# Normalised rows sent to slot order for the second routed FFN; its experts load them plainly and compute where results go

**Profiler page.** The page is one execution under the profiler, slowest core; times in us unless marked ns, Lnnn a source line. Parts: engine busy times, 40 slices in busy tenths (PEclk is TensorE's granted clock), DMA queues, the critical chain, the costliest instruction groups (busy, mean ns, idle before and its releaser), DMA issues.

```text
span 1227.0 us, 23266 instructions
## 1 busy us (share of the span) xinstructions
PE 885.6 (72%) x5434; PEld 767.8 (63%) x5434; DVE 774.1 (63%) x1915; ACT 606.0 (49%) x1570; POOL 771.9 (63%) x739
## 2 busy tenths in 40 slices
PE   3677207999999991258989877598788878888410
PEld 3555107999999991135566555587768767777410
DVE  4676406888888882446877764476566665666357
ACT  3333006888888881014433430376566565666321
POOL 1675766544444525774887577577777777777444
PEclk9888657999999996579989987799999999998665
DMA  9837006777777742332210030455444544553275
GB/s 336 298 121 234 1 7 189 246 233 235 241 237 229 238 152 87 94 93 76 82 39 1 19 89 1 122 189 164 157 159 152 168 157 153 176 159 109 95 289 194
DMA packets 102545, 184.55 MB, mean 150 GB/s; under 512 B 23894, under 2 KB 58088, under 8 KB 101470
## 3 DMA queue, kind: packets, MB, share of 16 engines
q1 hardware_dynamic: 70814, 131.26, 32.6%
q0 software_dynamic: 29568, 50.63, 13.8%
q10 hardware_dynamic: 2112, 2.10, 0.5%
HBM read 135.56 MB, written 61.93 MB: 161 GB/s over the span
## 4 chain that ended last, share of the span: by engine, by line
PE 38%; issue 18%; POOL 17%; DMA 13%; DVE 7%; SPq 2%; ACT 2%; POOLq 1%; DVEq 1%; ACTq 0%
PE bank L695 31%; POOL table L569 6%; DMA results<-y_sb,scatter_idx 5%; POOL x_sb L575 4%; PE bank L779 3%; POOL shared L641 3%; POOL results L580 3%; DMA x_sb<-xn_rows,gather_idx 3%; PE bank L796 3%; DVE x_res L1400 3%; SPq L495 2%; DMA table<-sent_entry,sent_idx 2%; DMA x_sb<-xn_rows,idx 1%; DMA xn_rows<-xn 1%; PE bank L709 1%
## 5 line engine op out<-in xcount | busy, mean ns | idle before, releaser
L575 POOL DMA_INDIRECT x_sb<-xn_rows,gather_idx x224 | 247.6, 1105 | 156.6 <-PE bank L779 83.6
L695 PE MATMUL bank<-wgu_sb,xT 128*128 128x352 f32 x1560 | 323.1, 344 | 7.0 <-DVE xT L1163 6.0
L695 PEld LDWEIGHTS bank<-wgu_sb,xT 128*128 128x128 f32 x1560 | 253.3, 195 | 12.8 <-DVE xT L1163 7.8
L695 PE MATMUL bank<-wd_sb,hT 88*128 88x256 f32 x1560 | 252.5, 298 | 0.5 <-DVE hT L1163 0.5
L569 POOL DMA_INDIRECT table<-sent_entry,sent_idx x192 | 204.4, 1065 | 62.8 <-issue 55.5
L695 PEld LDWEIGHTS bank<-wd_sb,hT 88*128 88x128 f32 x1560 | 204.3, 192 | 7.7 <-DVE hT L1163 3.7
L1163 DVE TENSOR_TENSOR xT<-bank,xT 128x256 fp32r<-128x256 f32 x260 | 109.4, 421 | 151.3 <-ACT xT L947 147.5
L947 ACT ACTIVATE y_sb<-bank 128x256 f32<-128x256 f32 x260 | 100.0, 385 | 175.3 <-DMA results<-y_sb,scatter_idx 113.2
L779 PE MATMUL bank<-ident,x_sb 128*128 128x128 f32 x520 | 106.3, 288 | 74.8 <-DMA x_sb<-xn_rows,gather_idx 46.5
L641 POOL DMA_INDIRECT shared<-y_rows,slot_idx x96 | 108.1, 1127 | 66.4 <-issue 28.6
L947 ACT ACTIVATE xT<-bank 128x256 fp32r<-128x256 f32 x260 | 98.7, 380 | 102.6 <-PE bank L779 101.2
(11 more groups left out here) (162 smaller groups left out, 1193.3 us busy)
## 6 DMA issues: line engine op xcount, KB each, us to landing
shared<-w_gu SPq DMA_DIRECT2D x132, 352.0 KB
shared<-w_d SPq DMA_DIRECT2D x132, 176.0 KB
y_rows<-y_sb SPq DMA_DIRECT2D x128, 128.0 KB
results<-shared SPq DMA_DIRECT2D x8, 1536.0 KB, 12.5
y_rows<-shared SPq DMA_DIRECT2D x5, 1536.0 KB
shared<-results SPq DMA_DIRECT2D x8, 768.0 KB, 7.7
xn_rows<-xn SPq DMA_DIRECT2D x8, 512.0 KB
x_sb<-xn_rows,gather_idx POOLq DMA_INDIRECT x224
```

The source lines that it names most:

```text
L575: nc.gpsimd.indirect_dma_start(out=dst, out_offset=None, in_=xn_rows[f], in_offset=bass.IndirectOffsetOnAxis(ap=idx_, axis=0), bounds_chec ...
L695: return nc.tensor.matmul(out_, lhsT, rhs, start=first, stop=last)
```

**Timings so far.**

| what | value |
|---|---|
| time, median of 3 | 1225.37 us (1221.9 to 1225.5) |
| time of the profiled execution | 1228.66 us |
| its span | 1227.0 us |
| busy: PE, DVE, POOL, ACT | 885.6, 774.1, 771.9, 606.0 us |
| mean granted TensorE clock | 0.877 of full speed |
| moved by DMA | 184.55 MB, mean 150 GB/s |

**Reference program.**

```python
def _L0_ffn_ref(hidden_states, gate_w, w_gate, w_up, w_down, sh_gate, sh_up, sh_down):
    TOP_K = 6                                   # E = 64 experts, F = 176
    C = CAP_FACTOR * ((A + E - 1) // E)         # A = 2048 * 6, so C = 384
    scores = jax.nn.softmax(x @ gate_w.T, axis=-1)
    topk_w, topk_idx = jax.lax.top_k(scores, TOP_K)
    ...
    buf = jnp.zeros((E, C, D), x.dtype).at[se, pos_c].add(jnp.where(valid[:, None], x[st], jnp.zeros((), x.dtype)))
    g = jnp.einsum('ecd,efd->ecf', buf, w_gate)
    u = jnp.einsum('ecd,efd->ecf', buf, w_up)
    eo = jnp.einsum('ecf,edf->ecd', jax.nn.silu(g) * u, w_down)
    gathered = eo[se, pos_c] * (sw * valid.astype(sw.dtype))[:, None]
    y = jnp.zeros_like(x).at[st].add(gathered).reshape(B, S, D)
    return y + _shared_swiglu(hidden_states, sh_gate, sh_up, sh_down)
...
x = x + 0.5 * _L0_ffn_ref(_layernorm(x, axis=-1), ...)
x = x + _L0_attn_ref(_layernorm(x, axis=-1), ...)
x = x + 0.5 * _L0_ffn_ref(_layernorm(x, axis=-1), ...)
```

**Modification.** For the second FFN, DVE writes the normalised rows into `x_sb`, each with its token's six slot keys and its token number times six behind the 256 values. POOL sends each such row of 1,056 bytes to each of its six slots in `slot_rows`; these 96 indirect DMAs stand where the 96 that sent table entries stood. In the second expert stage SyncE loads the two tiles of an expert with one plain DMA, POOL only scatters, and DVE works out each slot's result row: token number times six, plus the count of the token's keys that are above the slot's own. The second table, its loading and its transposes are gone, and so is `xn_rows` for the second FFN.

`slot_rows` is filled with blanks by 192 DMAs of 128 rows: 136 during the input of the first FFN, where the filling of `results` stood, and 56 within the first expert stage, one for each expert from the second round on. `results` is now filled during attention, each quarter when a group's residual has been added. The middle sequences of attention are unrolled on DVE and PE.

```diff
--- before.py
+++ after.py
...
+FILL_COLS = 8
+KEYS = D
+TOKEN6 = D + TOP_K
+XW = D + 8
+B_FILL = 1
+RES_FILLS = SENT // P // FILL_COLS
+FILLS = E * CT // B_FILL
+B_FILLS = (ROUNDS - 1) * ROUND_E
+A_FILLS = FILLS - B_FILLS
...
-    table = [nc.dram_tensor(f"table{f}", (SLOTS, 2), F32).ap() for f in range(FFNS)]
-    xn_rows = [nc.dram_tensor(f"xn_rows{f}", (N, D), F32).ap() for f in range(FFNS)]
+    table = nc.dram_tensor("table", (SLOTS, 2), F32).ap()
+    xn_rows = nc.dram_tensor("xn_rows", (N, D), F32).ap()
+    slot_rows = nc.dram_tensor("slot_rows", (SLOTS, XW), F32).ap()
...
+            def load_slots(b, e, used):
+
+                if used is not None:
+                    wait_alone(sp, s_xT_ps, used)
+                    wait_alone(sp, s_row_f, used - STEPS)
+                sp.dma_start(x_sb[:, b * MT:(b + 1) * MT, :],
+                             slot_rows[bass.ds(e * CAP, MAIN), :].rearrange("(c p) w -> p c w", p=P)).then_inc(s_slots_in[b], 16)
+
+            def load_experts():
+
+
                 for e in range(W_BUFS, ROUND_E):
-                    load_expert(e % W_BUFS, e, f * STEPS + (e - W_BUFS + 1) * MT)
+                    load_expert(e % W_BUFS, e, STEPS + (e - W_BUFS + 1) * MT)
+                    load_slots(e % W_BUFS, e, STEPS + (e - W_BUFS + 1) * MT)
                 with sp.Fori(1, ROUNDS) as r:
                     for e in range(ROUND_E):
-                        load_expert(e % W_BUFS, r * ROUND_E + e, r * ROUND + (f * STEPS + (e - W_BUFS + 1) * MT))
+                        used = r * ROUND + (STEPS + (e - W_BUFS + 1) * MT)
+                        load_expert(e % W_BUFS, r * ROUND_E + e, used)
+                        load_slots(e % W_BUFS, r * ROUND_E + e, used)
...
+            def blank_slots(i):
+
+                col = i * B_FILL
+                sp.dma_start(slot_rows.rearrange("(n p) w -> p n w", p=P)[:, bass.ds(col, B_FILL), :],
+                             blank_rows(B_FILL, XW)).then_inc(s_blank_slots, 16)
 
...
                             load_expert(e % W_BUFS, r * ROUND_E + e, r * ROUND + (e - W_BUFS + 1) * MT)
+                        if t % MT == 1:
+                            blank_slots(r * ROUND_E + (A_FILLS + t // MT - ROUND_E))
                         store(r, t - STORE_LAG)
...
+                    blank_slots(g * (A_FILLS // GROUPS) + i)
             for dst, src in ((wqkv_sb, wqkv), (wo_sb, woT)):
-                sp.dma_start(dst[:, :, :], src).then_inc(s_load_attn, 16)
+                sp.dma_start(dst[:, :, :], src).then_inc(s_load, 16)
             for dst, src in ((bv_sb, bv), (bo_sb, bo)):
-                sp.dma_start(dst[:, :], src).then_inc(s_load_attn, 16)
...
+                sp.dma_start(dst[:, :], src).then_inc(s_load, 16)
+            load_first(0)
+            load_table()
+            load_and_store()
+
+            sp.wait_ge(s_w_low, STEPS)
+            over_rounds(sp, 0, over_first(s_over[0]))
+            for i in range(Y_BUFS):
+                sp.wait_ge(s_stored[i], 16 * (STEPS // Y_BUFS))
+            sp.wait_ge(s_experts_done, 1)
+            sp.sem_inc(s_y_stored, 1)
+
+            res = results.rearrange("(i n p) c -> i p n c", p=P, n=FILL_COLS)
+            for g in range(GROUPS):
+                wait_alone(sp, s_added, (g + 1) * GT)
+                for i in range(RES_FILLS // GROUPS):
+                    sp.dma_start(res[g * (RES_FILLS // GROUPS) + i], blank_rows(FILL_COLS, D)).then_inc(s_blank_res, 16)
+
+            load_first(1)
+            for sent in s_rows_sent:
+                sp.wait_ge(sent, SENDS * GROUPS // 2)
+            sp.wait_ge(s_xnT_ps, 2 * GROUPS)
+            for e in range(W_BUFS):
...
+            def send_rows(g):
+
+
+                wait_alone(pool, s_slot, GROUPS + g + 1)
+                wait_alone(pool, s_meta, g + 1)
+                wait_alone(pool, s_xn, (GROUPS + g + 1) * GT)
+                for j in range(GT):
+                    for k in range(TOP_K):
+                        nc.gpsimd.indirect_dma_start(
+                            out=slot_rows, out_offset=bass.IndirectOffsetOnAxis(ap=slot_idx[:, g * GT + j, k:k + 1], axis=0),
+                            in_=x_sb[:, g % 2 * GT + j, :], in_offset=None, bounds_check=SLOTS - 1,
+                            oob_is_err=False).then_inc(s_rows_sent[g % 2], 16)
...
             def scatter(o, s, at, b, c):
+                wait_alone(pool, s_row_idx, at["base"] - STEPS + (s + 1))
                 wait_alone(pool, o["y"], at["base"] + (s + 1))
-
-                w = (s + SCATTER_LAG) % ROUND
-                i = scatter_idx[:, column(w):column(w) + 1] if at["tile"] is None else idx[:, 1, column(at["tile"]):column(at["tile"]) + 1]
-                scatter_rows(y_sb[:, s % Y_BUFS, :], i, s_result[s % Y_BUFS])
-
...
+            def experts_second():
+                pool.wait_ge(s_blank_res, 16 * RES_FILLS)
+                pipeline(pool, 1, {0: scatter})
+                over_rounds(pool, 1, over(s_over[1]))
                 pool.sem_inc(s_experts_done, 1)
...
-            send(0, 0, 0, first=True)
+            pool.wait_ge(s_blank, 16)
+            send(0, first=True)
             with pool.Fori(1, GROUPS) as g:
-                send(0, g, g)
-            experts(0)
+                send(g)
+            experts_first()
             pool.wait_ge(s_y_stored, 1)
-            pool.wait_ge(s_zero_row, ZERO_ROWS)
+            pool.wait_ge(s_blank_slots, 16 * FILLS + ZERO_ROWS)
             for g in range(GROUPS):
                 bring_back(g)
-            with pool.Fori(0, GROUPS) as g:
-                send(1, g, g + GROUPS)
-            experts(1)
+            for g in range(GROUPS):
+                send_rows(g)
+            experts_second()
 
             pool.wait_ge(s_added, TILES)
...
+            def rows_out(g):
+
+                return x_sb[:, g % 2 * GT:(g % 2 + 1) * GT, :]
+
+            def write_meta(tg, g):
+
+                rows = rows_out(g)
+                done.add(nc.vector.tensor_copy(rows[:, :, KEYS:KEYS + TOP_K], top_keys[:, :, 0:TOP_K]))
+                nc.vector.tensor_copy(rows[:, :, TOKEN6], token6[:, tg:tg + GT]).then_inc(s_meta, 1)
...
+            def row_index(o, s, at, b, c):
+
+
+                if at["over"]:
+                    e = dve.value_load(over_list[0:1, bass.ds(at["base"] + s, 1)], min_val=0, max_val=E - 1)
+                    dve.wait_ge(o["x"], at["base"] * 16 + 16 * W_BUFS)
+                    key_of = slot_key[:, bass.ds(e * CT + MT, 1)]
+                else:
+                    if c == 0:
+                        dve.wait_ge(s_slots_in[b], dma_count(at, s, X_BUFS) - ROUNDS * 32)
+                    col = s // MT * CT + s % MT
+                    if at["tile"] is None:
+                        key_of = slot_key[:, bass.ds(at["round"] * (ROUND_E * CT) + (col - ROUNDS * ROUND_E * CT), 1)]
+                    else:
+                        col = at["tile"] // MT * CT + at["tile"] % MT
+                        key_of = slot_key[:, col:col + 1]
+                buf = s if at["over"] else s % X_BUFS
+                nc.vector.tensor_scalar(is_later[:, buf, :], x_sb[:, buf, KEYS:KEYS + TOP_K], key_of, x_sb[:, buf, TOKEN6:TOKEN6 + 1],
+                                        ALU.is_gt, ALU.add, accum_out=row_f[:, s:s + 1]).then_inc(o["idx"] if at["over"] else s_row_f, 1)
+
+            def row_to_int(o, s, at, b, c):
+
+
+                if at["over"]:
+                    wait_alone(dve, o["idx"], at["base"] * 2 + (OVER_IDX[s] - 1))
+                    nc.vector.tensor_copy(over_idx[:, s:s + 1], row_f[:, s:s + 1]).then_inc(o["idx"], 1)
+                elif c == 1:
+                    dve.wait_ge(s_row_f, at["base"] - STEPS + (s + 1))
+                    if at["tile"] is None or at["tile"] >= ROUND:
+                        for t in (s - 1, s):
+                            dve.wait_ge(s_result[t % Y_BUFS], dma_count(at, t, Y_BUFS) - (ROUNDS + 1) * (16 * (ROUND // Y_BUFS)))
+                    nc.vector.tensor_copy(scatter_idx[:, s - 1:s + 1], row_f[:, s - 1:s + 1]).then_inc(s_row_idx, MT)
...
+            def slots_in(o, s, at, b, c):
+                slots_low(o, s, at, b, c)
+                row_index(o, s, at, b, c)
+
+            def hidden_and_rows(o, s, at, b, c):
+                hidden(o, s, at, b, c)
+                row_to_int(o, s, at, b, c)
+
+            def experts_second():
+                pipeline(dve, 1, {W_AHEAD: slots_in, 0: weights_low, W_AHEAD + 1: hidden_and_rows, W_AHEAD + 2: hT_low})
+                over_rounds(dve, 1, over(s_over[1], slots_in, hidden_and_rows))
...
```

More of the change, by code:

```diff
@@ L63 @@
 STORE_LAG = 12
-BACKS = 16 * TOP_K
+BACKS = 2 * 16 * TOP_K
+STORED = 16 * (STEPS // Y_BUFS)
 HALF_WINDOW = ROUND_E * CT // 2
 WINDOW_AHEAD = 6
-BLANK_ROWS = 12
-ZERO_ROWS = 16 * (1 + (E + BLANK_ROWS - 1) // BLANK_ROWS)
+FILL_COLS = 8
[7 more added lines that the diff above has]
+A_FILLS = FILLS - B_FILLS
+OVER_IDX = [min(2 * b + 3, 2 * W_BUFS) for b in range(W_BUFS)]
+assert A_FILLS % GROUPS == 0
```

(143 more changed lines are left out.)

134 lines of the change are left out of this document (62 added, 72 removed).

**Effect.** The edit saved 7.8% of the run time.

The changed kernel takes 1129.52 us (median; 1128.71 to 1134.61) beside 1225.43 us for the kernel before in the same comparison: a ratio of 0.9217, 95% interval 0.9192 to 0.9242, or 95.9 us less. The prediction was 1145 us, within a range of 1120 to 1185.

A forecast was written before the change was run, and what follows sets the result against it. POOL's two indirect DMAs for each tile were taken to bound the second expert stage, PE the first. Gains of 85 and 6 us less 11 of costs made 80 us, giving 1145 us, range 1120 to 1185.

The forecast's parts named there:

- The main cause: Second expert stage: POOL's gather and scatter for each tile set the pace; without gathers, almost the first stage's pace.
- The pace of the new stage: Second expert stage after the change: 2.25 us a tile, 288 us, with DVE gaining small operations and having little room.
- The old stage: Second expert stage before the change: 373 us for 128 tiles, 2.91 us each, with PE busy 307 us.
- The predicted gain of 85 us: Second expert stage: 288 us instead of 373 once the gathers are gone.
- 2.65 us a tile: Second expert stage before: POOL's best pace issuing a gather and a scatter back to back, read from three start times.
- The start of the stage: Between last send and first tile: one plain load replaces table, index copy and first gather, gaining about 6 us.
- that list: Between last send and first tile: table, index copy and first gather, given as 2.1 + 2.5 + 4.7 us and small pieces.
- The costs: 11 us forecast: First expert stage and attention: added fills perhaps 5 us, result filling and larger sends perhaps 6 more.
- The 56 fills in the first expert stage: First expert stage: 7.6 MB of added fills, with DMA engines already 0.73 busy, cost perhaps 5 us.
- The larger sends and the filling of the results during attention: 12.6 MB filled in bursts during attention, plus larger rows sent, cost perhaps 6 us.
- The way to end slower: DMA delays attention and first-stage weights, late scatters keep the second stage near 2.9 us a tile: about 1240 us; slower 0.04.

**Why the prediction was right, and what it sized wrongly.**

**The main cause, rightly named.** In the kernel before, POOL issued a gather and a scatter for each of the 128 tiles of the second expert stage, and their issue alone held that stage; PE, at 307 of 373 us busy, followed. The first expert stage, with one indirect DMA for each tile, showed the pace that PE allows. The change took the gather away, and the stretch from the first scatter to the last fell from 352.9 to 267.4 us, 85.5 of the 100.0 us between the two profiled executions; the medians differ by 95.9. With the gathers alone replaced by plain loads in the kernel before, on rows of consecutive tokens, the kernel took 1131.74 us beside 1226.49. With a second indirect DMA of only 8 bytes a row put back on POOL, whose data nobody reads, the changed kernel took 1206.15 us, 77 more than without; with rows of 1 KB, 1218.76 us. It is POOL's time for each indirect DMA that counts, 1.09 us and a gap of 0.3, not chiefly its bytes, and not the wait for its rows. The Trainium skill's page "Perfetto Trace Analysis", section "DMA Instruction — SWDGE (GPSIMD)", says that the end shown for such an instruction is the end of writing its descriptors, not of the transfer; the two runs agree: the row of an added gather is 1.04 us long in the median, both with 8 bytes and with 1 KB a row.

**The pace of the new stage: sized too slow.** The prediction gave 2.25 us a tile, because DVE was to gain an operation for each tile and had little room. It does gain them: 0.27 us for the comparison and its count, 0.08 for reading the accumulator, 0.16 for a cast every second tile, together 0.43 us a tile. DVE was busy for 246.93 of 283 us, and the pace is still PE's, 2.11 us. An engine at 0.87 busy, whose waits had been for other engines, absorbed them. That makes about 127 x 0.14 = 18 us too much in the forecast.

**The old stage: sized too long, which hid the error.** The prediction took a window of 373 us for the old stage; only 352.9 of them lie between the first scatter and the last, the rest is the wait for the first tile, the filling of the pipeline and the end. Its 288 us for the new stage stand against 267.4 measured in the same way. The predicted gain of 85 us agrees with the measured 85.5 only because both were about 20 us too long, which is luck. The 307 us for which PE was busy were not PE's need either: the same 2,048 matmuls took 274 us in the changed kernel, at a mean granted clock of 0.99 instead of 0.95.

Nor was 2.65 us a tile POOL's average pace: the few rows it was read from were short ones. Over the window from 777 to 1044 us of the kernel before, the two main groups of POOL are

```profile
L575 POOL DMA_INDIRECT x_sb<-xn_rows,gather_idx x81 | 98.6, 1217 | 24.7 <-issue 21.9 <-ACT y_sb L947 2.7
L580 POOL DMA_INDIRECT results<-y_sb,scatter_idx x80 | 85.0, 1063 | 24.5 <-issue 21.2 <-PE bank L779 3.1 <-ACT y_sb L947 0.3
```

where the numbers are total (us) and mean (ns) busy time and then the idle time before them: 1.22 + 1.06 us and two gaps of 0.3 are 2.88 us, about the pace of this stretch (2.87). POOL had no idle time beyond those gaps. The same trace shows when an indirect DMA took longer than the usual 1.02 us: when it began while DVE was computing the low part of the weights, a subtraction whose two inputs both lie in on-chip memory. First such a case, then one in which DVE began after POOL (start and duration in us):

```profile
893.44 0.89 DVE L1163 TENSOR_TENSOR wgu_sb<-shared,wgu_sb 128x704 fp32r<-128x704 f32 x1 [0.25 <-ACT wgu_sb L947]
893.51 1.73 POOL L575 DMA_INDIRECT x_sb<-xn_rows,gather_idx  x1 [0.30 <-issue]
...
905.49 1.02 POOL L575 DMA_INDIRECT x_sb<-xn_rows,gather_idx  x1 [0.30 <-issue]
905.66 0.89 DVE L1163 TENSOR_TENSOR wgu_sb<-shared,wgu_sb 128x704 fp32r<-128x704 f32 x1 [0.17 <-ACT wgu_sb L947]
```

Of the 239 indirect DMAs between 790 and 1133 us, the 163 that began outside such an operation took 1.02 to 1.04 us; the 55 that began with more than 0.3 us of one still to run took 1.46 us on average. That is what lies between 2.65 and 2.87 us a tile. It has nothing to do with the bytes: an added gather of 8-byte rows reached 1.74 us too.

**The start of the stage.** A gain of 6 us was forecast from the missing table, index copy and first gather; from the last send to the first scatter the traces show 22.0 us before and 14.8 after, a gain of about 7. The 2.1 us in that list are the landing of the last send, which stays (2.44 us after); from that landing to PE's first work 10.0 us fell to 3.2. With the table kept and only the loads made plain, this stretch took 16.3 us, so most of the gain comes from the plain loads, which spare the stage the 4.7 us from the issue of the first gather to its landing, and about 1.5 us are left for the table, as far as single executions show it.

**The costs: 11 us forecast, none found.** This term makes up most of the 15 us by which the forecast was too high. The 56 fills in the first expert stage were to cost 5 us: from the first gather to the first bringing back of results by token it is 283.7 us before and 283.8 after, and with the fills doubled the time was 1128.1 us, no longer than without. The larger sends and the filling of the results during attention were to cost 6 us: from the first bringing back to the last send it took 300.9 us before, 297.3 after, and between 297.5 and 302.3 in five variants of the changed kernel. PE held the first stage (259.55 of 261 us busy), and POOL's sends hardly changed: the median send takes 0.97 us on POOL with 8 bytes a row and with 1,056, and the 96 together 105.6 us before and 107.8 after. The change also unrolls the middle sequences of attention; what that gave was not measured apart, so for attention only the net effect is shown.

**The way to end slower** was to be bursts holding up attention, fills holding up weights, and scatters landing late. None of the three happened. The scatters landed a median of 2.4 us after their issue, 2.5 before; where ACT had waited for them, they had been issued late, behind POOL's gathers.

**What stays open.** Of the 100 us between the two spans, 4 lie ahead of the first expert stage and 3.6 in attention. The kernel before with plain loads, which keeps the old fills, starts its experts at 181.6 us instead of 184.7, and four kernels that differ only in their second stage start them between 179.6 and 182.7. These small differences are thus about as large as those between executions, and are not put down to the change. That DVE's operation lengthens POOL's indirect DMA is read from when the two coincide; no run moved one of them to test it.

**What to carry to other kernels.**

Count the instructions of the engine that issues indirect DMAs: here each cost 1.0 to 1.2 us on average and a gap of 0.3, nearly whatever its bytes, and two for each tile of 2.1 us of PE work were one too many. Rows can be sent to their final order in a phase where that engine has to send something anyway, carrying what is needed to compute where results go, and then be loaded by plain DMAs; 42 MB more were moved, and the time fell by 8%. Take a pace from the first repeated event to the last, leaving out a tail where the pattern changes, and not from a window over the whole stage, and charge added traffic only where a row shows an engine waiting for DMA.

**What the runs showed of the hardware that was not expected.**

Three memsets for each tile on POOL made DVE's cast of two values take 2.18 us instead of 0.16, ending with the last memset; the kernel lost 99 us (1226.74 against 1127.75 with one memset), where about 72 had been expected from the lengths of POOL's instructions. A compute instruction was therefore a poor stand-in for an indirect DMA in testing POOL's time. In the other direction, an indirect DMA that POOL began during DVE's subtraction for the low part of the weights, whose two inputs both lie in on-chip memory, took up to 1.73 us instead of 1.02 in the kernel before. Both are read from rows that coincide. And the DMA engines could be raised from a share of 0.84 to 0.92, 288 GB/s, in a stage held by PE with no change in its time.
